# The last two of sixteen experts turned, a fourth bank for sums, and weight rows read back from memory outside the core

### What is the reference?

```python
def _L1_ffn_ref(x, Wr, br, W1, b1, W2, b2):      # x: 512 tokens x 128, 16 experts, hidden 256
    logits = xt @ Wr + br
    probs = jax.nn.softmax(logits, axis=-1)
    w, idx = jax.lax.top_k(probs, 2)
    w = w / jnp.clip(jnp.sum(w, axis=-1, keepdims=True), 1e-09)
    comb = zeros.at[arange(T)[:, None], idx].add(w)
    h = gelu(jnp.einsum('td,edh->teh', xt, W1) + b1)
    o = jnp.einsum('teh,eho->teo', h, W2) + b2
    return xt + jnp.einsum('teo,te->to', o, comb)
...
x = x + 0.5 * _L1_ffn_ref(_layernorm(x), ...)
```

### What does the change do?

In the 16-expert stages experts 14 and 15 are computed with tokens on partitions (before: expert 15 alone), each half in a bank of its own; VectorE adds each tile of them to X with a weight for each partition. Fourteen experts are left for the spread rows. YBANKS goes from 3 to 4, the fourth bank being the one that also holds logits, turned weights and the second biases; the biases move to step 14, behind the sum of expert 11. The weight rows are written once for each stage to a tensor in the memory outside the core, and each row is spread from there over 128 partitions. Routing in the 16-expert stages takes its logits in step 0, its first choice in step 1 and its second choice and weights in step 2, each behind the remainder of the step before; the weights are turned at the end of step 3. The weight tile `cw` shrinks from eight copies to one. `join` is issued ahead of the last remainder. The 4-expert stages keep one expert with tokens on partitions, and take the new route of the rows and the new place of `join`. The diff, cut to its core:

```diff
-REPLICAS, SLOTS = 8, 16
-HBANKS, YBANKS = 4, 3
+HBANKS, YBANKS = 4, 4
 FFN_SIGNALS = (NORM_SIGNALS + "vstep logits shifted exped cw cwt cwt_s h_done g_done gh gl "
                "y_step y_last scaled summed joined turned_sum added_sum part x_out")
 
...
         self.per_expert = HT // PAIR
         self.steps = E * self.per_expert
         deep = self.per_expert == 2
-        self.logits, self.biased, self.choice, self.weights = (2, 2, 2, 3) if deep else (0, 0, 0, 1)
-        self.turn, self.b2_sum, self.b2_add = (4, 5, 5) if deep else (3, 4, 4)
+
+        self.direct = 1 if deep else 2
+        self.moving = E - self.direct
+        self.y_steps = self.moving * self.per_expert
+        self.logits, self.turn, self.b2_sum, self.b2_add = (2, 4, 5, 5) if deep else (0, 3, self.steps - 2, self.steps - 2)
         self.scale, self.lag = (6, 1) if deep else (5, 1)
-        self.last = (4, 5)
+        self.last = ((4, 5),) if deep else ((0, 1), (4, 5))
 
     def to_scale(self, s):
 
-        return [e for e in range(self.steps // self.per_expert - 1)
+        return [e for e in range(self.moving)
                 if min(max(self.per_expert * (e + 1) + self.lag, self.scale), self.steps) == s]
 
...
 
     def first_use(e):
 
+        if e == YBANKS - 1:
+            t.wait_ge(sig["cwt_s"], run + 1)
         if e >= YBANKS:
-            t.wait_ge(sig["scaled"], run * (E - 1) + e - YBANKS + 1)
+            t.wait_ge(sig["scaled"], run * plan.moving + e - YBANKS + 1)
 
...
 
     def last_high(s, part):
 
-        first, n = s % plan.per_expert == 0, s * PAIR
+        first, n, banks = s % plan.per_expert == 0, s * PAIR, plan.last[s // plan.per_expert - plan.moving]
         if run == 0 and n % w.tiles_per_piece == 0:
             t.wait_ge(w.split2, n // w.tiles_per_piece + 1)
-        if first:
-            t.wait_ge(sig["scaled"], run * (E - 1) + E - 3 + part)
+        if first and banks[part] >= HBANKS:
+            t.wait_ge(sig["scaled"], (run + 1) * plan.moving - (1 - part if plan.moving % 2 == 0 else 2 - part))
         t.wait_ge(sig["gh"], run * steps + s + 1)
         for k in range(PAIR):
             rows = slice((n + k) * P, (n + k + 1) * P)
             for i in range(HT):
-                out, g = tile(m.bank[plan.last[part]], i), tile(m.gh[s % RING][:, k, :], part * HT + i)
+                out, g = tile(m.bank[banks[part]], i), tile(m.gh[s % RING][:, k, :], part * HT + i)
                 t.matmul(out, g, w.w2h[:, rows], start=first and k == 0 and i == 0, stop=False, skip_group_check=True)
                 t.matmul(out, g, w.w2l[:, rows], start=False, stop=False, skip_group_check=True)
 
     def last_low(s, part):
 
-        final, n = s == steps - 1, s * PAIR
+        final, n, banks = (s + 1) % plan.per_expert == 0, s * PAIR, plan.last[s // plan.per_expert - plan.moving]
         t.wait_ge(sig["gl"], run * steps + s + 1)
...
     def second_biases():
 
         t.wait_ge(sig["cwt_s"], run + 1)
+        if plan.moving >= YBANKS:
+            t.wait_ge(sig["scaled"], run * plan.moving + (plan.moving - YBANKS) // YBANKS * YBANKS + YBANKS)
...
-        if s == plan.turn:
+        if s == plan.turn and w.hidden_router:
             turn_weights()
         if s == plan.b2_sum:
             second_biases()
-        second_layer_high(s - 2)
-        second_layer_low(s - 2)
-    for s in range(steps - 2, steps - plan.per_expert):
+        if s - 2 < plan.y_steps:
+            second_layer_high(s - 2)
+            second_layer_low(s - 2)
+        if s == plan.turn and not w.hidden_router:
+            turn_weights()
+    for s in range(steps - 2, plan.y_steps):
         second_layer_high(s)
         second_layer_low(s)
     for part in range(HALVES):
-        for s in range(steps - plan.per_expert, steps):
+        for s in range(plan.y_steps, steps):
             last_high(s, part)
...
-            a.wait_ge(sig["y_step"], run * (steps - 1) + s - RING + 1)
-        if s == plan.turn and not w.hidden_router:
+            a.wait_ge(sig["y_step"], run * plan.y_steps + s - RING + 1)
+        if s == plan.turn + 1 and not w.hidden_router:
...
     sp.wait_ge(sig["cwt_s"], run + 1)
-    for e in range(E - 1):
+    sp.dma_start(m.rows_dram[0:E, :], m.cwt[0:E, :]).then_inc(m.rows_out, 16)
+    sp.wait_ge(m.rows_out, 16 * (w.rows_before + run + 1))
+    for e in range(w.plan.moving):
         if e >= RING:
 
-            sp.wait_ge(sig["scaled"], run * (E - 1) + e - RING + 1)
-        rows = m.cwt[e::SLOTS, :].unsqueeze(1).broadcast_to([REPLICAS, P // REPLICAS, S])
-        sp.dma_start(m.rep[e % RING][:, :], rows).then_inc(m.spread[e % RING], 16)
+            sp.wait_ge(sig["scaled"], run * w.plan.moving + e - RING + 1)
+        sp.dma_start(m.rep[e % RING][:, :], m.rows_dram[e:e + 1, :].broadcast_to([P, S])).then_inc(m.spread[e % RING], 16)
...
-        v.scalar_tensor_tensor(self.q, self.p, 0.5, self.over_experts(self.s3), ALU.mult, ALU.mult).then_inc(steps.sem, steps.one())
-        v.wait_ge(steps.sem, steps.now())
-        copies = self.q.rearrange("p j (r e) -> p j r e", r=1).to_broadcast([P, CH, REPLICAS, self.E])
-        v.tensor_copy(cw, copies).then_inc(self.sig["cw"], 1)
+        v.scalar_tensor_tensor(cw, self.p, 0.5, self.over_experts(self.s3), ALU.mult, ALU.mult).then_inc(self.sig["cw"], 1)
...
-        if s == plan.biased:
-            route.biased(low[:, 0:CH * E * (1 if w.hidden_router else 2)])
-            route.first_choice()
-        if s == plan.choice:
-            route.second_choice()
-        if s == plan.weights:
-            route.weights()
+        if w.hidden_router:
+            if s == 2:
+                route.biased(low[:, 0:CH * E])
+                route.first_choice()
+                route.second_choice()
+            if s == 3:
+                route.weights()
+        else:
+            if s == 0:
+                route.biased(low[:, 0:2 * CH * E])
+            if s == 1:
+                route.first_choice()
+            if s == 2:
+                route.second_choice()
+                route.weights()
         ready = plan.to_scale(s)
         early = len(ready) if s == steps - 1 else 1 if s == plan.scale else 0
         for e in ready[:early]:
             scale_expert(e)
+        if s == steps - 1:
+            join()
         split_g(s)
         for e in ready[early:]:
             scale_expert(e)
...
             if w.residual_norm:
                 v.wait_ge(sig["part"], run + 1)
             add_second_biases()
-    for e in plan.to_scale(steps):
-        scale_expert(e)
-    join()
+
+    y_lasts = HALVES * plan.direct
+
+    def add_expert(d, j):
+
+        part = j // HT
+        v.wait_ge(sig["y_last"], run * y_lasts + part * plan.direct + d + 1)
+        x, e = m.X[:, j, :], plan.moving + d
+        return v.scalar_tensor_tensor(x, tile(m.bank[plan.last[d][part]], j % HT), m.cw[:, j, e:e + 1], x, ALU.mult, ALU.add)
+
+    def add_before_last(part):
+        for d in range(plan.direct - 1):
+            for j in range(part * HT, (part + 1) * HT):
+                add_expert(d, j).then_inc(steps_done.sem, steps_done.one())
+
+    steps_done = sig["steps"]
+    add_before_last(0)
+    if plan.direct > 1:
+        v.wait_ge(steps_done.sem, steps_done.now())
     add_collected()
 
     def add(j):
-        v.wait_ge(sig["y_last"], run * HALVES + j // HT + 1)
-        x = m.X[:, j, :]
-        v.scalar_tensor_tensor(x, tile(m.bank[plan.last[j // HT]], j % HT), m.cw[:, j, 0, E - 1:E], x, ALU.mult, ALU.add).then_inc(sig["x_out"], 1)
+        if plan.direct > 1 and j == HT:
+            add_before_last(1)
+            v.wait_ge(steps_done.sem, steps_done.now())
+        add_expert(plan.direct - 1, j).then_inc(sig["x_out"], 1)
 
     next_norm.after(add, not w.hidden_router)
...
-        m.cw, m.cwt = sb("cw", [P, CH, REPLICAS, SLOTS]), sb("cwt", [P, S])
+        m.cw, m.cwt = sb("cw", [P, CH, 16]), sb("cwt", [16, S])
...
-        m.spread = [sem(f"spread{i}") for i in range(RING)]
+        m.spread, m.rows_out = [sem(f"spread{i}") for i in range(RING)], sem("rows_out")
+        m.rows_dram = nc.dram_tensor("weight_rows", (16, S), F32, kind="Internal").ap()
```

More of the change, by code:

```diff
@@ L273, in turn_weights @@
         for j in range(CH):
-            ins = t.transpose(tile(low, j), m.cw[:, j, :, :].rearrange("p r e -> p (r e)"), m.ident[:, :])
+            ins = t.transpose(tile(low[0:E, :], j), m.cw[:, j, 0:E], m.ident[:, :])
         ins.then_inc(sig["cwt"], 1)
@@ L334, in last_low @@
                 rows = slice((n + k) * P, (n + k + 1) * P)
-                ins = t.matmul(tile(m.bank[plan.last[part]], i), tile(m.gl[s % RING][:, k, :], part * HT + i), w.w2h[:, rows],
+                ins = t.matmul(tile(m.bank[banks[part]], i), tile(m.gl[s % RING][:, k, :], part * HT + i), w.w2h[:, rows],
                                start=False, stop=final and k == PAIR - 1, skip_group_check=True)
@@ L338, in last_low @@
             ins.then_inc(sig["y_last"], 1)
-        elif part == 1:
```

(33 more changed lines are left out.)

### Where does the old version spend its time?

How to read it: one execution, slowest core, us unless ns; L and a number is a source line. 1 busy time by engine, 2 the same in 40 slices (tenths; PEclk the granted TensorE clock), 3 DMA queues, 4 the chain that set the end, 5 groups by cost and what they waited for, 6 DMA issues and landing times.

```text
span 299.2 us, 3987 instructions; the slowest of 8 cores (293.9 to 299.2 us)
## 1 busy us (share of the span) xinstructions
PE 261.5 (87%) x1448; PEld 203.5 (68%) x1448; DVE 188.4 (63%) x378; ACT 182.7 (61%) x290; POOL 135.3 (45%) x109
## 2 busy tenths in 40 slices
PE   4589997897999997798988889997779979899965
PEld 2477886765566456686876668886756857688855
DVE  2238767689666317356776875896646876667753
ACT  2299772474567666499806868886014478688830
POOL 3266733047221303738602699898120110178870
PEclk9697999699999999599999999999679999999995
DMA  5998310000000000001300144443000001444421
GB/s 110 308 346 290 75 42 2 0 0 1 2 0 2 0 2 0 0 2 37 70 2 0 24 97 106 113 114 73 3 0 0 2 0 37 97 108 111 116 59 36
DMA packets 8323, 17.89 MB, mean 60 GB/s; under 512 B 736, under 2 KB 2032, under 8 KB 8048
## 3 DMA queue, kind: packets, MB, share of 16 engines
q1 hardware_dynamic: 8304, 17.64, 23.0%
HBM read 7.94 MB, written 0.26 MB: 27 GB/s over the span
## 4 chain that ended last, share of the span: by engine, by line
PE 56%; DVE 17%; DMA 8%; ACT 7%; POOL 5%; issue 4%; POOLq 1%; SPq 0%; DVEq 0%
DMA ffn_rep<-cwt 6%; PE psum L310 5%; PE psum L301 4%; PE psum L821 4%; PE psum L302 4%; PE psum L786 4%; PE psum L215 4%; PE psum L216 4%; PE psum L217 4%; PE psum L842 3%; POOL ffn_scaled L629 3%; DMA kept_L_w_raw<-in_L_w 2%; DVE ffn_gl L535 2%; DVE xn L136 2%; ACT ffn_g L410 2%
## 5 line engine op out<-in xcount | busy, mean ns | idle before, releaser
L535 DVE TENSOR_TENSOR ffn_gl<-ffn_g,ffn_gh 128x1024 fp32r<-128x1024 f32 x48 | 64.1, 1339 | 26.4 <-ACT ffn_gh L414 26.3
L410 ACT ACTIVATE ffn_g<-psum,small_s 128x512 f32<-128x512 f32 x96 | 61.9, 685 | 18.9 <-PE psum L217 15.2
L629 POOL TENSOR_TENSOR ffn_scaled<-ffn_scaled,ffn_scaled 128x512 f32<-128x512 f32 x28 | 54.4, 1943 | 30.7 <-DVE ffn_scaled L549 28.7
L414 ACT ACTIVATE ffn_gh<-ffn_g 128x1024 fp32r<-128x1024 f32 x48 | 50.9, 1061 | 1.5
L549 DVE TENSOR_TENSOR ffn_scaled<-psum,ffn_rep 128x512 f32<-128x512 f32 x36 | 24.8, 690 | 19.1 <-DMA ffn_rep<-cwt 8.8
L302 PE MATMUL psum<-ffn_gh,kept_L_w_low 128*128 128x512 f32 x84 | 33.3, 397 | 0.0
L216 PE MATMUL psum<-xTh,kept_L_w_low 128*128 128x512 f32 x80 | 31.7, 396 | 0.0
L145 POOL TENSOR_TENSOR ln_rstd<-ln_ve,neg_half 128x2 f32<-128x2 f32 x12 | 8.4, 702 | 50.3 <-DVE ln_ve L100 50.3
L995 DVE TENSOR_REDUCE neg_max<-psum 128x2 f32<-128x1024 f32 (+3 forms) x32 | 25.0, 819 | 9.6 <-PE psum L792 9.4
L936 ACT ACTIVATE probs_pT<-psum 128x512 f32<-128x512 f32 (+1 forms) x48 | 23.2, 528 | 12.7 <-PE psum L821 10.5
L165 ACT ACTIVATE xTh<-psum 128x256 fp32r<-128x256 f32 x12 | 4.6, 384 | 41.6 <-PE psum L158 41.6
(11 more groups left out here) (214 smaller groups left out, 555.4 us busy)
## 6 DMA issues: line engine op xcount, KB each, us to landing
ffn_rep<-cwt SPq DMA_DIRECT2D x36, 256.0 KB
kept_L_w_raw<-in_L_w SPq DMA_DIRECT2D x2, 2048.0 KB, 16.0
kept_L_w_raw<-in_L_w SPq DMA_DIRECT2D x8, 256.0 KB, 7.8
cos_sin<-in_cos_sin SPq DMA_DIRECT2D x1, 512.0 KB, 19.6
kept_L_proj_raw<-in_L_proj SPq DMA_DIRECT2D x1, 320.0 KB, 19.2
X_s<-in_X SPq DMA_DIRECT2D x1, 256.0 KB, 3.5
kept_L_qkvo_raw<-in_L_qkvo SPq DMA_DIRECT2D x1, 256.0 KB, 7.4
out<-X_s SPq DMA_DIRECT2D x2, 128.0 KB, 1.9
```

The costliest lines, as they stand in the source:

```text
L410: a.activation(m.g[s % RING][:, k, :], H[n % HBANKS], ACT.Gelu, bias=w.b1[:, n:n + 1]).then_inc(sig["g_done"], 1)
L414: a.activation(m.gh[s % RING][:, :, :], m.g[s % RING][:, :, :], ACT.Copy).then_inc(sig["gh"], 1)
L535: v.tensor_tensor(m.gl[s % RING][:, :, :], m.g[s % RING][:, :, :], f32(m.gh[s % RING][:, :, :]), ALU.subtract).then_inc(sig["gl"], 1)
L629: g.tensor_tensor(now, now, last, ALU.add).then_inc(sig["summed"], 1)
```

### What were the times without the change?

| | before |
|---|---|
| median of 3 runs, us | 312.5 (301.11, 313.62, 312.5) |
| the profiled execution: time, us | 301.2 |
| its span, slowest core, us | 299.2 |
| spans of the 8 cores, us | 293.9 to 299.2 |
| busy in the span: TensorE matmul, VectorE, ScalarE, GpSimd | 87%, 63%, 61%, 45% |
| mean granted TensorE clock of the cores | 0.927 to 0.961 |

### What was predicted before the run?

TensorE was taken as nearly gapless between waits at both stage ends, the spread rows pacing the end; about 8 us (tail) plus 2 us (head) off 301.1, less 2 us kept back, gave 293 us, between 287 and 303.

### What happened to the run time?

Faster: a run takes 1.4% less time than it did.

| | before | changed |
|---|---|---|
| all executions, us | 301.11, 313.62, 312.5, 301.22, 301.21, 302.46 | 305.26, 307.23, 300.5, 297.31, 297.5, 302.19 |
| median of all, us | 301.84 | 301.35 |
| ratio, with 95% interval | 1 | 0.9859 (0.982 to 0.9898) |
| profiled execution: time, spans of the cores, us | 301.2; 293.9 to 299.2 | 300.5; 284.7 to 298.7 |

The change makes the kernel 1.4% faster, about 4.2 us of 301.2 (0.0141 x 301.2). Some executions of a kernel run with the cores of a die at a lower granted clock and take longer; the ratios leave them out, and since the profile of the changed kernel is of that kind, what follows uses stages and waits and not its span.

A forecast was written before the change was run, and what follows sets the result against it.

The forecast's parts named there:

- a sum of 10: Whole kernel: about 8 us at the tails and 2 us at the heads of the 16-expert stages, off 301.1 us.
- kept back 2 us of its sum: Whole kernel: 2 us of the 10 us not counted as gain, for waits that the later rows make.
- The tail, forecast 8 us: End of both 16-expert stages: idle time and clock won back, less the second turned expert's extra work, about 8 us.
- the idle 7.0 us and 3.8 us of lost clock: 16-expert tails: last scaling and join fall under matmuls, removing 7.0 us idle; the clock returns, 3.8 us in both stages.
- 2.6 us for the second turned expert: 16-expert stages: 24 narrow matmuls, about 2.7 us, against 1.4 for six wide ones; 2.6 us more in both.
- The head, forecast 2 us: Start of both 16-expert stages: two waits go, a new wait for the weights' turning costs 3.0 us; 2 us left.
- The wait for the first remainder: Heads of the 16-expert stages: TensorE's wait for the first remainder, 3.2 us, goes.
- the turning of the weights: 16-expert heads: TensorE meets it some 1.5 us before the weights are ready, 3.0 us in both stages.
- The wait for a free bank: Heads of the 16-expert stages: TensorE's wait for a free bank, 1.9 us, goes.
- The rival of a spread still at 110 GB/s: Spread starts 3 us later, sets each stage's end: 3.5 us more per stage, 308 us; slower by over 2%: 0.09.
- The write ahead of the rows: Before the first row: writing to outside memory adds an estimated 2 us, covered by the fourth bank if rows come faster.
- the 4-expert stages stay as they are within half a us: 4-expert stages: time unchanged within half a us.

### Why was the prediction wrong?

The prediction said 293 us, a gain of 8 of 301.1 after a sum of 10 (2 us at the heads of the two 16-expert stages, 8 us at their tails). Measured were 1.4%, about 4.2 us, and 5.4 us in the two stages.

**The main cause.** The tail did lose what the prediction named: TensorE stood 7.0 us ahead of the collect in two stages and now does not. But up to half of it went into a wait that the prediction never looked at. The change puts the bias product into step 14, in the bank that is now the fourth for sums; there it waits until VectorE has scaled expert 11, and that scaling stands behind the remainder of step 13. TensorE waits up to 2.1 us in a stage and 2.0 to 4.0 us in both, by core, and six of eight cores run at 1.2 GHz for a while afterwards (3.3 us in both stages on the mean). With expert 11 scaled ahead of that remainder and nothing else changed, the wait was gone in all cores, none ran at 1.2 GHz at the end of these stages, and the two stages took 3.6 us less (54.9 + 53.3 against 56.4 + 55.4 us, median cores). That is most of the 4.6 us by which the stages missed the sum of 10. With the bias product moved to step 11 instead and VectorE's order left as it was, the wait went too, but the stages took only 1.9 us less; so the wait for the bank is worth 1.9 us by one way and 3.6 us together with VectorE's order. The median core's whole span was 289.0 us with expert 11 scaled first, 292.75 in the changed kernel and 296.65 before. For the slowest core the experiment gave a ratio of 0.9776 (0.9667 to 0.9886), which overlaps the changed kernel's 0.9859: there the size is not shown.

The prediction kept back 2 us of its sum for waits that later rows would make. The main wait was another one, so that this brought the forecast nearer to the measured time is luck.

**The tail, forecast 8 us: measured 2.7.** The step that failed is the sum that took the idle 7.0 us and 3.8 us of lost clock as given back, less 2.6 us for the second turned expert, and put the wait of the moved bias product at nothing. Even with that wait removed the tail gave 6.3 us (15.1 + 15.0 - 13.1 - 12.9, and 2.2 for the bias product, which moved there), so the gain was also sized 1.7 us too high. Part of that is the core: the idle 7.0 us are the slowest core's, the eight cores have 5.7 to 7.0 us, 6.3 on the mean.

**The price of the second turned expert** was not where the gain went: with expert 15 alone turned, the tails took 3.5 us more.

**The head, forecast 2 us: measured 2.7**, the bias product set aside. The wait for the first remainder (3.2 us) went as said; the turning of the weights waits 1.1 us a stage, where I had said 1.5. The wait for a free bank (1.9 us in both stages) was to go, covered by the fourth bank; in three of eight cores 0.8 to 1.3 us of it stayed in the second stage, behind a row that VectorE had waited 2.5 to 3.0 us for, and the other five got a wait of about 1 us for a later remainder instead. So the total of the head came near for partly other reasons. Nor is it a separate gift of the routing: with the routing back at its old place the heads were no longer, and the tails grew by 2.4 us.

**Rows through outside memory.** The rival of a spread still at 110 GB/s didn't come: rows move at up to 178 GB/s in a slice of the page, against 97 to 116 before. With the old spread and its eight copies of the weights put back, the kernel took 307 to 317 us, 11.1 us more in the two stages, which is that rival's mechanism. The old spread walked its source with 8 copies as the outermost dimension, and the DMA engines were 0.48 busy for 108 GB/s. The Trainium skill (DMA: Bandwidth & Descriptors, "Why a DMA increments its semaphore by 16 and not by 1") says that the number of engines is the largest up to 16 that divides the slowest dimensions of both sides, so 8 here and 16 with 128 partitions outermost. The trace agrees: the share stays just under a half with the old spread, and is 0.57 for 165 GB/s with the new one, more than 8 of 16 engines could give. But the change also moves the source of the rows out of the core, and no run separates the two. The prediction had the direction from the load slices, without this reason.

**Stages and the slowest core.** The write ahead of the rows was estimated at 2 us and took 1.4 to 1.6 us in most stages, but 3.4 to 4.8 us in single cores in the first stage of the kernel. Over the profiles of the kernels that have the write, eight cores had such a late write; in five of them the stage took 40.0 to 42.3 us instead of about 37.6 and TensorE's granted clock fell to a mean of 0.82 to 0.91 in its second part, in three the clock stayed at 1.00 and the stage took 36.9 to 38.4 us. The metric is the slowest core, so such a core can take what the others gain: the kernel before with this route of the rows alone was 2.0 us shorter in the median core and not measurably in the slowest; "the 4-expert stages stay as they are within half a us" held for the median core only (37.7 and 37.5 us). How much of the kernel's time this costs on average was not measured.

### What carries over to other kernels?

A small piece of work that is moved into a shared bank takes on the waits of that bank: before it is moved, read which engine frees the bank, and what that engine does just before. When an idle stretch is counted as won, go through every instruction that the change puts into the same stage, also those that it names only in passing. And read medians of the cores beside the slowest: a gain in most of them can hide behind one late transfer.

### What did the runs show of the hardware?

- A remainder of 128 x 1024 on VectorE takes 1.22 us when it starts first, and 2.28 us when it starts while GpSimd is at a sum (it starts at 279.63, GpSimd's two sums run from 277.18 to 280.83); it ends about 1.1 us after that sum. The Trainium skill (SBUF — State Buffer, "SBUF: two separate sides") says that a VectorE instruction with two SBUF inputs and a GpSimd instruction that reads SBUF take the shared port pair by an exclusive lock, for the whole instruction, whichever starts first. The trace agrees. It is part of why expert 11's scaling was late, and over the whole kernel the 48 remainders took 72.1 us against 64.1 before, in the slowest cores.
- With the bias product in step 11, two waits of TensorE of 0.32 and 0.48 us were followed by half the granted clock in one core, while the same stage in the other cores kept 2.4 GHz behind waits of the same kind and was 2 us shorter. In core 1 of the changed kernel a wait of 1.90 us was followed by matmuls at 0.39 us, the full clock. So the length of a wait alone doesn't say whether the clock falls.
